# Recurrence output in four chunks, three of them finished in mixing round 1, and weight folding on ScalarE

### What is the reference?

```
def step(c, xt):                                   # 4 steps, 1024 tokens each
    ft = sigmoid(xt @ wf.T + c @ uf.T + bf)
    it = sigmoid(xt @ wi.T + c @ ui.T + bi)
    gt = tanh(xt @ wc.T + c @ uc.T + bc)
    return ft * c + it * gt
h  = tanh(x1 @ wo.T + c_final @ uo.T + bo)
x2 = layernorm(x1 + h)
for l in range(4):                                  # x starts as x2
    h = layernorm(x, ln1_w[l]); prev = time_shift(h)
    k = (h * mix_k + prev * (1 - mix_k)) @ k_w.T    # v and r alike; then the scan, the channel mix
```

### What was edited?

The output of the recurrence is made in four chunks of two token tiles (256 tokens) in four PSUM banks, and not in two halves. Only chunk 0 is finished in the recurrence block; the sums, statistics, powers and normalisations of chunks 1 to 3 move into slots 1 to 3 of the mixing block. The tanh is written into x2, and x2 is finished in place. ScalarE multiplies the shares into the mixing weights with activations of one layer each, between its gates; GpSimd keeps only the eight shares, now ahead of the power of the last batch. TensorE's transposes of x1 and of its own tokens are put ahead in its order. The two sines move to the tail, the decay rates to the start of the mixing block.

```diff
+def finish_sum(nc, dve, keep, c):
+
+    rec, x2 = keep["rec"], keep["x2"]
+    dve.wait_ge(rec["hidden_done"], c + 1)
+    here = slice(c * REC_CT, (c + 1) * REC_CT)
+    nc.vector.tensor_tensor(x2[:, here, :], keep["stream"][:, here, :], x2[:, here, :], ALU.add).then_inc(rec["sum_done"], 1)
+    dve.wait_ge(rec["sum_done"], c + 1)
+    row_statistics(nc, rec, x2, here)
+    mean_and_variance(nc, dve, rec, NB + c, here)
+
+
+def finish_power(nc, pool, keep, c):
+    one_over_deviation(nc, pool, keep["rec"], NB + c, slice(c * REC_CT, (c + 1) * REC_CT))
+
+
+def finish_rows(nc, dve, keep, c):
+    here = slice(c * REC_CT, (c + 1) * REC_CT)
+    normalise_rows(nc, dve, keep["rec"], NB + c, keep["x2"], keep["x2"], here).then_inc(keep["rec"]["x2_done"], 1)
+
...
+        out_tok = lambda c: (misc[:, 0:REC_CT * C], misc[:, BANK:BANK + REC_CT * C], gate_ps[0][:, 0:REC_CT * C],
+                             gate_ps[1][:, 0:REC_CT * C])[c].rearrange("p (n c) -> p n c", c=C)
...
+            def output_from_own(c):
+
+                if c >= HALVES:
+                    pe.wait_ge(gates_done, gate_count(LAST, 0, c - HALVES))
+                out = out_tok(c)
+                nc.tensor.matmul(out, ones_row[:, :], out_bias[:, None, :].to_broadcast([1, REC_CT, C]), start=True, stop=False)
+                for t in range(REC_CT):
+                    nc.tensor.matmul(out[:, t, :], own_T[:, cols(c * REC_CT + t)], w_out[:, :], start=False, stop=False)
+
+            def output_from_state(c):
+
+                pe.wait_ge(state_done, state_count(NB, c * REC_CT // HT))
+                for t in range(REC_CT):
+                    mm = nc.tensor.matmul(out_tok(c)[:, t, :], state[:, cols(c * REC_CT + t)], u_out[:, :], start=False, stop=(t == REC_CT - 1))
...
+            gates_from_state(2, 0)
+            turn_x1(nc, pe, keep, LAST, misc)
+            gates_from_state(2, 1)
+            for a in range(HALVES):
+                gates_from_x(LAST, a)
+            turn_own()
+            gates_from_state(LAST, 0)
             pe.wait_ge(own_T_done, 1)
             pe.wait_ge(const, 1)
-            for a in range(HALVES):
-                output_from_own(a)
-            for a in range(HALVES):
-                output_from_state(a)
+            output_from_own(0)
+            output_from_own(1)
+            gates_from_state(LAST, 1)
+            output_from_state(0)
+            output_from_state(1)
+            output_from_own(2)
+            output_from_own(3)
+            output_from_state(2)
+            output_from_state(3)
...
+            for n in range(3):
+                fold_into_weights(nc, act, keep["mix"], n)
+            gates(2, 0)
+            copy_x1_T(nc, act, keep, LAST, misc)
+            gates(2, 1)
+            fold_into_weights(nc, act, keep["mix"], 3)
+            fold_norm_into_channel_keys(nc, act, keep["mix"])
+            act.wait_ge(own_turned, 1)
+            nc.scalar.copy(own_T[:, :], misc[:, :]).then_inc(own_T_done, 1)
             for a in range(HALVES):
-                act.wait_ge(out_ready, a + 1)
-                nc.scalar.activation(hidden[:, half_tiles[a], :], misc_tok[:, half_tiles[a], :], ACT.Tanh).then_inc(hidden_done, 1)
-            phase_waves_and_decay(nc, act, keep["mix"], keep["ff"])
+                gates(LAST, a)
+            for c in range(NT // REC_CT):
+                act.wait_ge(out_ready, c + 1)
+                here = slice(c * REC_CT, (c + 1) * REC_CT)
+                nc.scalar.activation(x2[:, here, :], out_tok(c), ACT.Tanh).then_inc(hidden_done, 1)
...
+            finish_sum(nc, dve, keep, 0)
+            finish_rows(nc, dve, keep, 0)
...
+            mixing_shares(nc, pool, keep["mix"])
             one_over_deviation(nc, pool, rec, LAST, slice(0, NT))
-            fold_mixing_weights(nc, pool, keep["mix"])
-            for a in range(HALVES):
-                one_over_deviation(nc, pool, rec, NB + a, half_tiles[a])
+            finish_power(nc, pool, keep, 0)
...
+def fold_into_weights(nc, act, mix, n):
+
+    act.wait_ge(mix["shares_ready"], 2 * MIX_SHARED + 1)
+    name = ("k", "v", "r", "cr")[n]
+    for dst, share in ((name + "_before", 2 * n + 1), (name, 2 * n)):
+        for l in range(LAYERS):
+            here = slice(l * C, (l + 1) * C)
+            ins = nc.scalar.activation(mix[dst][:, here], mix[name][:, here], ACT.Copy, scale=mix["shares"][:, share, l:l + 1])
+    ins.then_inc(mix["weights_ready"], 1)
+
+
+def fold_norm_into_channel_keys(nc, act, mix):
+
+    for l in range(LAYERS):
+        here = slice(l * FFN, (l + 1) * FFN)
+        ins = nc.scalar.activation(mix["ck"][:, here], mix["ck"][:, here], ACT.Copy, scale=mix["vectors"][:, l, NORM2:NORM2 + 1])
+    ins.then_inc(mix["weights_ready"], 1)
...
+                if s == FIRST_FF + 7:
+                    phase_waves(nc, act, keep["ff"])
                 ff(s - 7, sine_of, 0)
...
+                if s == FIRST_FF + 7:
+                    phase_coefficient()
...
+                if s == 1:
+                    finish_sum(nc, dve, keep, 1)
+                    finish_sum(nc, dve, keep, 2)
+                    negate_decay()
+                    finish_rows(nc, dve, keep, 1)
+                    dve.wait_ge(keep["rec"]["x2_done"], 2)
+                    tm_statistics(1)
+                    tm_aggregate(1)
+                    tm_add_eps(1)
                 at(s - 1, running_maximum)
+                if s == 1:
+                    finish_sum(nc, dve, keep, 3)
                 ff(s - 5, fs_add_eps)
                 mixed_at(s - 2, divide)
                 ff(s - 7, add_wave, 1)
                 whole(s - 3, cap_cr)
                 ff(s - 6, round_off, 0)
-                at(s, tm_statistics)
+                if 2 <= s < NCH:
+                    finish_rows(nc, dve, keep, s)
+                    dve.wait_ge(keep["rec"]["x2_done"], s + 1)
+                if s != 1:
+                    at(s, tm_statistics)
...
-                at(s - 1, tm_rsqrt)
+                if s != 2:
+                    at(s - 1, tm_rsqrt)
+                if s == 1:
+                    finish_power(nc, pool, keep, 1)
+                    finish_power(nc, pool, keep, 2)
+                    tm_rsqrt(1)
```

More of the change, by code:

```diff
@@ L42 @@
 MOMENT_STEPS = 3
+REC_CT = 2
 def recurrence_constants(nc, keep, sb):
@@ L53, in recurrence_constants @@
     keep["rec"] = {n: sb("rec_" + n, shape) for n, shape in shapes.items()}
-    for n in ("w_in", "own_done", "att_out", "att_added", "moments_done", "rstd_done", "x1_done", "x1_turned", "x1_T_done"):
+    for n in ("w_in", "own_done", "hidden_done", "sum_done", "x2_done", "att_out", "att_added", "moments_done", "rstd_done", "x1_done", "x1_turned", "x1_T_done"):
         keep["rec"][n] = sem(n)
@@ L722, in phase_fractions, with phase_waves @@
     nc.vector.scalar_tensor_tensor(bias_turns[:, :], b1, 0.1 / TWO_PI, whole[:, :], ALU.mult, ALU.add).then_inc(setup, 1)
-def phase_waves_and_decay(nc, act, mix, ff):
+def finish_sum(nc, dve, keep, c):
[11 more added lines that the diff above has]
+    normalise_rows(nc, dve, keep["rec"], NB + c, keep["x2"], keep["x2"], here).then_inc(keep["rec"]["x2_done"], 1)
+def phase_waves(nc, act, ff):
     whole, sine, cosine, setup = (ff[n] for n in ("whole", "sine", "cosine", "setup"))
@@ L731, in phase_waves_and_decay, with decay_rates @@
     nc.scalar.activation(cosine[:, :], cosine[:, :], ACT.Sin, scale=SIN_SCALE).then_inc(ff["phase_waves"], 1)
+def decay_rates(nc, act, mix):
     nc.scalar.preload_act_table_set("natural_log_exp_and_others")
@@ L758, in recurrence @@
         first_bias = sb("first_bias", [C, NG])
-        hidden, summed = sb("hidden", [P, NT, C]), sb("summed", [P, NT, C])
         gate = [sb(f"gate_{n}", [C, T]) for n in GATES]
@@ L763, in recurrence @@
         misc = ps("misc")
-        misc_tok = misc[:, :].rearrange("p (n c) -> p n c", c=C)
         gate_ps = [ps(f"gate_ps_{n}") for n in GATES]
+        out_tok = lambda c: (misc[:, 0:REC_CT * C], misc[:, BANK:BANK + REC_CT * C], gate_ps[0][:, 0:REC_CT * C],
+                             gate_ps[1][:, 0:REC_CT * C])[c].rearrange("p (n c) -> p n c", c=C)
         const = sem("const")
@@ L772, in recurrence @@
         summands_done, state_done = sem("summands_done"), sem("state_done")
-        out_ready, hidden_done, sum_done = sem("out_ready"), sem("hidden_done"), sem("sum_done")
+        out_ready, hidden_done = sem("out_ready"), rec["hidden_done"]
         LAST = NB - 1
@@ L840, in _ @@
                     gates_from_x(b, a)
[L841 to L852, removed]
-                    for a in range(HALVES):
-                        gates_from_x(b + 1, a)
+            gates_from_state(1, 0)
+            pe.wait_ge(first_bias_done, 1)
+            pe.wait_ge(last_done, QUARTERS)
+            attention_out(nc, keep, LAST, misc)
+            gates_from_state(1, 1)
+            for a in range(HALVES):
+                gates_from_x(2, a)
+            gates_from_state(2, 0)
+            turn_x1(nc, pe, keep, LAST, misc)
```

(64 more changed lines are left out.)

### What does the profiler show before the change?

The page is one execution under the profiler, slowest core; times in us unless marked ns, Lnnn a source line. Parts: engine busy times, 40 slices in busy tenths (PEclk is TensorE's granted clock), DMA queues, the critical chain, the costliest instruction groups (busy, mean ns, idle before and its releaser), DMA issues. The chain is left out here.

```text
span 597.7 us, 10526 instructions; the slowest of 8 cores (583.2 to 597.7 us)
## 1 busy us (share of the span) xinstructions
PE 522.1 (87%) x3496; PEld 281.0 (47%) x3496; DVE 391.4 (65%) x985; ACT 449.1 (75%) x743; POOL 138.4 (23%) x175
## 2 busy tenths in 40 slices
PE   2956999999999999999999999974799899895865
PEld 1622333333343333343334334442678788774654
DVE  1511444455768546775466659975799999988466
ACT  1444999999989999989999932452589888884545
POOL 8000000000001000010000101923566566555234
PEclk9957999999999999999999989985799999997679
DMA  7899987758776788778771146000000000000000
GB/s 181 213 138 235 197 177 158 150 125 184 167 161 135 127 174 188 166 98 179 115 156 26 20 99 196 2 0 1 1 1 2 1 2 2 2 2 0 0 2 18
DMA packets 22263, 56.75 MB, mean 95 GB/s; under 512 B 6209, under 2 KB 8642, under 8 KB 21954
## 3 DMA queue, kind: packets, MB, share of 16 engines
q1 hardware_dynamic: 22178, 56.03, 45.5%
q10 hardware_dynamic: 32, 0.07, 0.1%
HBM read 34.84 MB, written 17.04 MB: 87 GB/s over the span
## 5 line engine op out<-in xcount | busy, mean ns | idle before, releaser
L511 ACT ACTIVATE att_probs<-att_slot 128x1024 f32<-128x1024 f32 (+2 forms) x320 | 269.2, 997 | 22.3 <-PE att_slot L419 16.0
L619 DVE SCALAR_TENSOR_TENSOR att_probs<-att_probs,att_causal 128x256 f32<-128x256 f32 x192 | 96.3, 512 | 109.7 <-ACT att_probs L511 108.3
L449 PE MATMUL att_sums<-att_probs,att_v_strips 128*32 128x512 f32 (+3 forms) x1536 | 158.8, 502 | 0.9 <-issue 0.6
L419 PE MATMUL att_slot<-att_q_rows,att_k_rows 49*128 49x512 f32 (+3 forms) x768 | 130.7, 409 | 15.3 <-DMA att_k_rows<-parts 7.9
L419 PEld LDWEIGHTS att_slot<-att_q_rows,att_k_rows 49*128 49x128 f32 x768 | 63.6, 189 | 140.4 <-ACT att_probs L511 108.4
L120 POOL TENSOR_TENSOR rec_rstd<-rec_var_eps,rec_neg_half 128x8 f32<-128x8 f32 (+1 forms) x6 | 9.9, 1644 | 362.5 <-DVE rec_var_eps L113 362.5
L449 PEld LDWEIGHTS att_sums<-att_probs,att_v_strips 128*32 128x32 f32 x1536 | 33.8, 108 | 50.5 <-issue 42.3
L496 ACT ACTIVATE att_hi<-att_slot 128x1024 fp32r<-128x1024 f32 x16 | 16.4, 1025 | 26.3 <-PE att_slot L375 17.3
L1285 PE MATMUL mix_ring<-mix_c_xk,mix_from_ck 128*128 128x256 f32 x112 | 29.7, 411 | 6.6 <-DVE mix_c_xk L1594 6.6
L532 DVE SCALAR_TENSOR_TENSOR att_lo<-att_slot,att_hi 128x1024 fp32r<-128x1024 f32 x16 | 19.6, 1225 | 19.7 <-ACT att_hi L496 19.7
L593 DVE TENSOR_TENSOR y_strips<-att_sums,att_before 128x512 f32<-128x512 f32 x32 | 22.0, 686 | 11.2 <-PE att_sums L449 11.2
(11 more groups left out here) (238 smaller groups left out, 861.3 us busy)
## 6 DMA issues: line engine op xcount, KB each, us to landing
att_q_rows<-parts SPq DMA_DIRECT2D x96, 128.0 KB, 4.1
att_k_rows<-parts SPq DMA_DIRECT2D x96, 128.0 KB, 6.7
parts<-att_hi SPq DMA_DIRECT2D x16, 512.0 KB, 3.3
parts<-att_lo SPq DMA_DIRECT2D x16, 512.0 KB, 4.0
den<-in_xT SPq DMA_DIRECT2D x4, 512.0 KB, 9.9
rec_x_in_tok<-in_x SPq DMA_DIRECT2D x4, 512.0 KB, 5.9
num<-y_strips SPq DMA_DIRECT2D x63, 32.0 KB
den<-y_strips SPq DMA_DIRECT2D x63, 32.0 KB
```

Of the source, the lines that this page charges most:

```text
L419: mm = nc.tensor.matmul(slot[:, to:to + queries.stop - queries.start], k_rows[gi % 2][rows, h, keys], q_rows[gi % 2][rows, h, queries], st ...
L449: mm = nc.tensor.matmul(sums[STRIP * h:STRIP * h + STRIP, from_:to], v_strips[:, j, HPG * gi + h, :], probs[i % RING][:, h, from_ - lo_:to ...
L511: nc.scalar.activation(probs_of(m), scores_of(g, m), ACT.Square).then_inc(squared, 1)
L619: nc.vector.scalar_tensor_tensor(diag, diag, 1.0, causal[:, None, :].to_broadcast([P, n_heads_of(m), P]), ALU.add, ALU.mult).then_inc(prob ...
```

### How fast was the old version?

| what | us |
|---|---|
| median of 3 runs | 599.67 |
| profiled execution, its own time | 599.56 |
| span of its slowest core (core 3) | 597.7 |
| spans of the 8 cores | 583.2 to 597.7 |
| TensorE busy | 522.1 |
| VectorE busy | 391.4 |
| ScalarE busy | 449.1 |
| GpSimd busy | 138.4 |

### Faster or slower?

Faster: a run takes 0.97% less time than it did.

The changed kernel takes 592.99 us (median of 4 runs, 590.93 to 593.79), against 599.47 us before, timed together. The ratio is 0.9903, 95% interval 0.9883 to 0.9924: about 5.8 us faster, clear of the uncertainty of the measurement, and short of 2%. The prediction of 597.6 us lies 4.6 us above the measured time. Its range ended at 593.5 us; carried by the ratio to the 599.67 us from which the forecast started, the measured time is 593.85 us.

The account below looks back on a forecast made before the run. It took one chain passing between engines, from the third recurrence step to mixing round 2, as the bound. Minus 4.1 plus 1.8 plus 0.4, about minus 2 us, took 599.67 to 597.6 us, range 593.5 to 600.6.

Parts of the forecast that it names:

- 7 us go from this stretch: Last recurrence state to next phase: 10.3 us before; with only chunk 0 finished there, 7 us go.
- the normalisation of x1 start 1.8 us later: Recurrence block, GpSimd: the eight shares now run ahead of the power, so normalising x1 starts some 1.8 us later.
- the copy of x1 slide by 2.3 us: Recurrence, ScalarE: the first 24 foldings, some 7 us, stand ahead of the gates; the x1 copy slides about 2.3 us.
- the last state 2.9 us later: End of recurrence: with the copy's slide and turn_own moved ahead, the last state comes about 2.9 us later.
- VectorE running free of GpSimd: Recurrence: GpSimd no longer slows VectorE, but TensorE's order binds; no gain was credited.
- 1.8 us back in the first rounds: Early mixing rounds: sums, normalisations and statistics of the moved chunks outgrow VectorE's 4.08 us idle time, giving back 1.8 us.
- 0.4 us on the tail for the sines: Tail of the mixing block: the sines moved there cost about 0.4 us.
- The forecast sum: Whole kernel: minus 4.1 for the phase, plus 1.8 for the rounds, plus 0.4 for the tail, about minus 2 us.

### Why was the prediction right in direction and too small in size?

The main cause of the measured outcome is the shorter way from the last recurrence state to the mixing block: 10.67 us before, 3.11 us after (medians over the cores). Two things make it. Only one chunk is normalised ahead of the block boundary: with all four chunks normalised ahead of it the stretch was 7.74 us and the ratio to before 0.9945, against 0.9903 for the change. And the output comes in four chunks, whose first two have their tanh before the last state ends, where VectorE waited 3.70 us for the first tanh before; this second part is read from the rows and was not run by itself. The folding's move is what keeps this gain: with the folding back on GpSimd the ratio was 1.0014. It makes no gain by itself: moved alone in the kernel before, the ratio was 1.0016. Nor does it have to leave GpSimd: with the folding there and its one long instruction cut into four pieces the ratio was 0.9918.

One part of the change no run tested. Before, ScalarE made the sines and the decay rates behind its last tanh, in the recurrence block, and took 3.1 us for it with two table loads, hidden behind VectorE's normalisation. In the changed kernel the last tanh ends 2.56 us after the last state, and VectorE's last row 2.75 us after it. An estimate from these rows: had ScalarE's 3.1 us stayed there, the block would have ended 5.7 us after the last state, so moving them away is worth some 2.9 us of the 7.56.

- The forecast said that 7 us go from this stretch. It was 7.56 us, and in the way it said: VectorE needs 3.1 us behind the last state (about 3 forecast), and TensorE with ScalarE 2.6 us (3.3 forecast).
- It said that the shares, put ahead of the power on GpSimd, let the normalisation of x1 start 1.8 us later. This step failed. GpSimd sat idle there. The constants landed 16.9 to 20.4 us after the start of the recurrence, and the shares were finished 1.3 to 3.1 us before VectorE's variance on every core. The power started when it did before (23.5 to 23.9 us after the start).
- It said that the folding ahead of the gates makes the copy of x1 slide by 2.3 us. This step failed too. The folding did take 7.1 us, but the copy didn't slide (31.8 us after the start of the recurrence on the slowest core, 32.2 before; 31.9 and 33.7 by the cores' medians). TensorE had finished the gates' sums meanwhile, so ScalarE caught up, a gate every 0.57 us and not every 0.86 us, and the copy now stands ahead of the gates of the second half.
- From this slide and the transposes of the own tokens put ahead it put the last state 2.9 us later. It came 0.98 us later. That is the term that was sized wrongly, by 1.9 us.
- It gave nothing for VectorE running free of GpSimd, since TensorE's order binds. The order does bind: VectorE waits 1.97 us for the last gate on every core, behind 2.6 us in which TensorE makes own-token output. But the freedom from GpSimd counted too. With the folding alone moved the last state came 1.75 us sooner than before; against that, the changed kernel's is 2.73 us later. That 2.73 lies near the 2.9 of the forecast is chance, as the forecast got its number from a slide that didn't come. And with the folding put back on GpSimd, one sum of VectorE took 4.62 us instead of 1.28, TensorE waited 4.12 us for it on five cores, and the last state came 5.9 us later. The new order had made TensorE depend on that sum.
- It gave 1.8 us back in the first rounds. The stretches up to round 4 gave back 1.21 us, and rounds 4 to 12 another 0.59 us that it had not named.
- It put 0.4 us on the tail for the sines. The tail became 1.35 us shorter. With the sines and their coefficient moved back, the tail was 2 us longer by the cores' medians and the kernel's time unchanged within the interval (0.9910 against 0.9903), so what the tail is worth in the kernel's time isn't settled.

The sum by the cores' medians is 7.56 less 0.98, 1.21 and 0.59, plus 1.35: 6.1 us, beside 6.3 us for the whole. The forecast sum was 2 us. Its largest miss is the last state (1.9 us), then the tail, which it had 0.4 us longer and which came 1.35 us shorter.

### What carries over to other kernels?

A phase boundary that all engines wait at should stand behind as little work as possible: finish what the next phase needs first, and do the rest where an engine waits in it. Here moving three of four chunks behind the boundary was worth about 2.5 us. Work put ahead of a wait on an engine that is idle, or behind which the next engine can catch up, costs less than its length; look at what releases the next instruction before charging it. Before moving an instruction ahead in one engine's order, look at what its input is exposed to: here one long GpSimd instruction undid the whole gain, and four short ones with the same work did not.

### What did the runs show of the hardware?

A VectorE sum of 128x1024 with two SBUF inputs took 1.28 us alone, 2.06 us beside GpSimd instructions of 512 columns, and 4.62 us where it met one of 2048 columns. With the folding on GpSimd, TensorE idled 4.1 us on five cores, and its granted clock fell to 0.50 (1.2 GHz) on all five: on three of them ahead of the 8 transposes that followed, which took 1.97 us instead of 1.04, and on two only in the gates behind them. On the other three cores TensorE idled 0.67 to 0.99 us at that place and the clock stayed at 1.00; it also did behind idle times of up to 1.56 us with the long instruction cut into four. A 128x128 scaling on ScalarE took 0.29 us in a row of 24.
